# Attention with a ring of three PSUM pairs: the maximum's matmuls issued ahead of the score's in each step

### Which function is being tuned?

```python
# b = 8 sequences, t = 512 rows, 16 heads of 8 columns
scores = jnp.einsum('bhqd,bhkd->bhqk', q, k) / math.sqrt(D_HEAD)   # q, k after rotary embedding
probs = jax.nn.softmax(scores, axis=-1)
out = jnp.einsum('bhqk,bhkd->bhqd', probs, v)
out = jnp.transpose(out, (0, 2, 1, 3)).reshape(b, t, d)
return out @ w_out + b_out
```

### Which lines change?

In each step the maximum's pair of matmuls is issued ahead of the score's pair, and the turns of the ring are numbered to match: between the 16 maxima that run alone at the start and the 16 scores that run alone at the end, the maximum has the even turn and the score the odd one.

```diff
         def max_turn(at, n):
             i = at.u * PAIRS + n
-            return i if i < ALONE else ALONE + 2 * (i - ALONE) + 1
+            return i if i < ALONE else ALONE + 2 * (i - ALONE)

         def score_turn(at, n):
             i = at.u * PAIRS + n
-            return ALONE + (2 * i + 0 if i < LAST else LAST + i)
+            return ALONE + (2 * i + 1 if i < LAST else LAST + i)

         def wait_for_ring(pe, turn):
...
             elif before < ALONE + 2 * LAST:
                 i, second = divmod(before - ALONE, 2)
                 if second == 0:
+                    pe.wait_ge(row_max_done, ALONE + i + 1)
+                else:
                     pe.wait_ge(exp_done, i + 1)
-                else:
-                    pe.wait_ge(row_max_done, ALONE + i + 1)
...
+                        if (of := maximum_in(t, k // 2)) and k % 2:
+                            score_for_max(*of)
                         if now and k % 2:
                             score(now, k // 2)
-                        if (of := maximum_in(t, k // 2)) and k % 2:
-                            score_for_max(*of)
                         if past and k == COUNT:
```

### What did one profiled run look like?

How to read it: one execution, slowest core, us unless ns; L and a number is a source line. 1 busy time by engine, 2 the same in 40 slices (tenths; PEclk the granted TensorE clock), 3 DMA queues, 4 the chain that set the end, 5 groups by cost and what they waited for, 6 DMA issues and landing times. The chain is left out here.

```text
span 1212.7 us, 19840 instructions
## 1 busy us (share of the span) xinstructions
PE 876.4 (72%) x5072; PEld 495.4 (41%) x5073; DVE 809.0 (67%) x2266; ACT 572.3 (47%) x1085; POOL 403.7 (33%) x457
## 2 busy tenths in 40 slices
PE   2231999722688898889888988871899827579867
PEld 1120788600232333333333333320788714356534
DVE  5455666563587979897988788515566548467654
ACT  1001555460166656665666666631455415444446
POOL 4776466510201113231323131124666601021033
PEclk9999999955599989998999899855899958889979
DMA  9412333228163617271616160002332134211033
GB/s 223 76 52 71 88 87 85 67 88 140 29 105 78 124 45 131 62 135 39 121 44 107 44 107 11 27 19 53 81 89 86 64 110 125 61 36 53 27 111 106
DMA packets 117063, 97.15 MB, mean 80 GB/s; under 512 B 20608, under 2 KB 104576, under 8 KB 114944
## 3 DMA queue, kind: packets, MB, share of 16 engines
q1 hardware_dynamic: 108288, 78.20, 29.5%
q0 software_dynamic: 8704, 18.11, 4.9%
HBM read 54.50 MB, written 41.22 MB: 79 GB/s over the span
## 5 line engine op out<-in xcount | busy, mean ns | idle before, releaser
L1192 DVE TENSOR_REDUCE heads_row_max<-heads_ring_ps 128x2 f32<-128x1024 f32 x256 | 310.4, 1220 | 86.3 <-PE heads_ring_ps L973 85.6
L1118 ACT ACTIVATE heads_prob<-heads_ring_ps 128x1024 f32<-128x1024 f32 x256 | 257.2, 1023 | 154.9 <-PE heads_ring_ps L954 154.8
L973 PE MATMUL heads_ring_ps<-heads_kx,heads_qx 64*128 64x512 f32 x512 | 117.6, 458 | 59.0 <-ACT heads_prob L1118 32.9
L942 PE MATMUL heads_value_ps<-heads_prob,heads_vx 128*32 128x512 f32 x1024 | 147.4, 649 | 5.0 <-ACT heads_prob L1118 4.9
L954 PE MATMUL heads_ring_ps<-heads_qx,heads_kx 64*128 64x512 f32 x512 | 128.8, 505 | 7.2 <-DVE heads_row_max L1192 7.2
L954 PEld LDWEIGHTS heads_ring_ps<-heads_qx,heads_kx 64*128 64x128 f32 x512 | 50.0, 195 | 142.9 <-issue 88.3
L1356 POOL DMA_INDIRECT moe_b_sorted_x<-route_xn,route_at_now x64 | 66.8, 1043 | 110.7 <-DVE route_at_now L1486 81.3
L973 PEld LDWEIGHTS heads_ring_ps<-heads_kx,heads_qx 64*128 64x128 f32 x512 | 52.0, 198 | 93.2 <-ACT heads_prob L1118 44.5
L1765 POOL DMA_INDIRECT moe_a_sorted_y<-moe_a_expert_y,moe_a_expert_place x72 | 68.9, 958 | 49.8 <-issue 30.1
L1765 POOL DMA_INDIRECT moe_b_sorted_y<-moe_b_expert_y,moe_b_expert_place x72 | 68.8, 955 | 43.5 <-issue 29.3
L1356 POOL DMA_INDIRECT moe_a_sorted_x<-route_xn,route_at_now x64 | 65.7, 1027 | 31.8 <-issue 24.5
(11 more groups left out here) (309 smaller groups left out, 1886.6 us busy)
## 6 DMA issues: line engine op xcount, KB each, us to landing
heads_qx<-heads_spilled SPq DMA_DIRECT2D x64, 128.0 KB, 4.1
heads_kx<-heads_spilled SPq DMA_DIRECT2D x64, 128.0 KB, 6.0
heads_spilled<-heads_hi SPq DMA_DIRECT2D x48, 128.0 KB, 2.4
moe_a_expert_x<-moe_a_sorted_x SPq DMA_DIRECT2D x72, 66.0 KB
moe_b_expert_x<-moe_b_sorted_x SPq DMA_DIRECT2D x72, 66.0 KB, 1.8
heads_result<-moe_a_sorted_y SPq DMA_DIRECT2D x8, 512.0 KB, 4.7
heads_spilled<-heads_lo SPq DMA_DIRECT2D x32, 128.0 KB, 2.4
ffn_a_result<-moe_b_sorted_y SPq DMA_DIRECT2D x8, 512.0 KB, 4.2
```

The costliest lines, as they stand in the source:

```text
L942: last = nc.tensor.matmul(value_ps[32 * j:32 * j + 32, :], vx[at.par][:, c, 4 * g + j, :], prob[2 * (s % 2) + j // 2][:, j % 2, :], start= ...
L973: last = nc.tensor.matmul(ring_ps[max_turn(at, n) % 3][:, low, :], rows(qx[at.par], head)[:, tile * P:(tile + 1) * P], rows(kx[at.par], he ...
L1118: nc.scalar.activation(prob[n % 4][:], ring_ps[score_turn(now, n) % 3][:], ACT.Exp, scale=float(DH) ** -0.5).then_inc(exp_done, 1)
L1192: nc.vector.tensor_reduce(row_max[:, q, :, slot % 2, tile], ring_ps[max_turn(at, n) % 3][:], AX_X, ALU.max).then_inc(row_max_done, 1)
```

### How fast was the old version?

| | |
|---|---|
| median of 3 runs | 1212.64 us (1198.64 to 1216.89) |
| the profiled execution: its own time, and the span of its profile | 1214.52 us, 1212.7 us |
| TensorE (PE) matmuls busy | 876.4 us, 72% |
| VectorE (DVE) busy | 809.0 us, 67% |
| ScalarE (ACT) busy | 572.3 us, 47% |
| GpSimd (POOL) busy | 403.7 us, 33% |
| matmul pairs for the maxima: first to last start | 293.9 to 771.2 us |
| matmul pairs for the scores: first to last start | 327.8 to 801.6 us |

### What did the forecast say?

The prediction took TensorE's waits for the readers of the attention stage's PSUM pairs to decide the change: 12 + 6 - 10 = +8 us on 1212.64, so 1220 us, range 1194 to 1246.

### Did it help?

Slower: a run takes 1.9% more time than it did.

The changed kernel takes 1231.01 us (median of 4 runs, 1219.99 to 1236.69); the kernel before took 1208.55 us (median of 4, the three above and one of 1204.46; 1198.64 to 1216.89). The ratio is 1.0187, 95% interval 1.0135 to 1.024: slower, by 22.5 us; whether by more than 2% the interval leaves open. All ratios here leave out executions more than 1.5% above the fastest of the same kernel, while the medians are over all of them. The profiled execution of the changed kernel took 1236.69 us and its span is 1234.8 us, the longest of the four; that of the kernel before, 1214.52 us, is also above its median, and the two spans are 22.1 us apart.

The account below looks back on a forecast made before the run.

Parts of the forecast that it names:

- The swap of the tight turn: Attention stage's PSUM ring: the tight dependence moves from ScalarE's exponential, 1.023 us, to VectorE's reduction, 1.220 us.
- one step of slack against two: Score's pair waiting for VectorE's row maximum: 25.1 us in 34 cases with two steps; one step adds an estimated 6 us.
- The sum of the waits: Attention stage: 12 us for the longer reduction plus 6 us for less slack minus 10 us back, net +8 us.
- 40 us of waits that go: Maximum's pair waiting for the exponential: about 40 us in 61 cases over the whole stage disappear.
- 58 us that come in their place: Score's pair waits for the reduction instead: the 40 us replaced, 12 us for its longer time, 6 us for less slack.
- 10 us that come back: VectorE gets its pair about 0.34 us earlier each step and the next sequence's products come sooner: estimated 10 us back.
- Only waits change: Whole change: nothing is added or removed, so only the waits between engines differ.
- The other side, faster: Values' or projection matmuls already cover the reduction; two thirds of 40 us go unreplaced, about 1186 us; over 2% faster: 0.20.

### Why was the prediction right in kind and short in size?

The forecast was 1220 us, +8 us on the 1212.64 us then measured, with a range of 1194 to 1246 us; the kernel took 1231.01 us against 1208.55 us, +22.5 us. Direction and range held, the size did not.

**The main cause.** The score's matmul pair now waits for the row maximum of the step just before, on VectorE, where the maximum's pair used to wait for the exponential on ScalarE. The matmuls' wait for the row maximum rose from 7.2 to 51.2 us, their wait for the exponential fell from 32.9 to 2.0 us. A sequence (one of the eight that the stage takes one after the other) became 1.2 to 2.3 us longer by the order alone, where TensorE kept its full clock. Beyond that the clock fell to 1.2 GHz more often.

- **The swap of the tight turn: right.** The forecast had the tight wait move from the exponential to the reduction, the longer reader on the busier engine. With the reduction cut to half of the keys, 0.69 us instead of 1.22 us, the new order became the faster one, 1169.15 us against 1181.89 us. With the values put between the maximum's and the score's pair, the wait for the row maximum fell to 22.1 us and the kernel to 1213.57 us, at a mean granted clock as low as the change's (0.890 and 0.888).
- **What makes a turn tight.** The forecast counted one step of slack against two. Counted in turns the two orders are alike: every pair waits for the reader of the pair three turns back, and two pairs stand between. What differs is the other work in the gaps between steps: the tight wait spans one gap, the other two. The values' matmuls (1.06 us) fill every second gap, so they cover the tight wait in half of the steps; 67 of the change's 68 waits for the row maximum came in the other half.
- **The sum of the waits: near, in part by luck.** Forecast were 40 us of waits that go, 58 us that come in their place, and 10 us that come back, +8 us. On the matmuls 30.9 us went and 44.0 us came, +13.1 us, and the waits for VectorE's `by_cos` and `o` gave 6.7 us back, +6.4 us in all. Each of the three terms was too large, by three tenths to a half, and the errors cancelled. The 40 us came from the waits of weight loads, which overlap the matmuls: from 420 to 740 us the weight loads waited 26.5 us for the exponential before and still 23.2 us after. The new waits come from VectorE's other work more than from the 0.2 us by which the reduction is longer: the longest, 1.71 us, stands behind a normalisation of 2.07 us.
- **"Only waits change": the step that failed.** From the first maximum's pair to the end of the last score's, the stage took 23.6 us more (508.2 to 531.8 us). TensorE's idle time there grew by 7.8 us (73.4 to 81.2), close to the forecast; the other 15.8 us are longer busy time, for which the sum had no term. Part of that is the clock. In six of the eight sequences, compared one by one, the mean granted clock was 1.00 in three before and in two after, and as low as 0.90 after. An estimate from the first five of them in the two profiles: they took 314.68 us after (from 358.95 to 673.63) and 299.93 us before (355.86 to 655.79), 14.75 us more. At the full clock the first was 1.16 us longer, and the only later one (60.82 us) 1.89 us longer than the mean of the two of before; 1.16 + 4 x 1.89 = 8.7 us. The other 6 us are the clock. The sixth, at 0.94 in both, was 0.87 us longer. So about six tenths of the lengthening there are the longer sequence and four tenths the clock. Whole executions make the clock's part smaller: at a mean clock of 0.886 and 0.888 the changed kernel took 1231.0 us, and the kernel before, at 0.887 to 0.889, took 1209.55 to 1214.28 us (executions taken beside the kernel with the values moved), so 17 to 21 us of the loss stay where the clock is about the same. The longer sequence is the larger part; the split is no finer than that.
- **The clock's falls and the idle time.** In the 6 us after the copy of the values' projection TensorE was idle for 2.21 us in the change and 1.07 us before. A matmul product added there, whose result nobody reads, cut that to 0.88 us; five of six sequences then ran at the full clock, and the kernel with more work took 1222.64 us, 0.8% above the kernel before in place of 1.9%. The Trainium skill ("TensorE: Matmul & The Clock Gate", What's actually happening) says that the low clock is the default and activity releases it; the trace agrees in this stretch, with 0.74 granted right after the idle time and 1.00 there in most sequences once it was filled. Idle time does not decide alone: one sequence of the change had the same stretch and no fall, and one of the filled ones fell. The same product in the kernel before made it 0.5% slower; it cut the idle time there to 0.4 us, and four of six sequences still had a fall, later on.
- **The other side, faster:** the prediction's case was that the values' and projection matmuls cover the reduction. With the values in every second gap only, they don't in the other steps.

What stays open: a sequence at the full clock grew by more than the matmul waits in it account for (idle time from 58.55 - 51.52 = 7.03 to 60.82 - 52.32 = 8.50 us, the rest in busy time). The Trainium skill ("Perfetto Trace Analysis", Tensor Engine Instruction) says that the profile estimates the end of a matmul, so busy time isn't split further here; no run here shows that. Nor was it tried to keep the clock equal in both kernels, and why it falls in some sequences and not in others is not shown.

### What carries over to other kernels?

Where two readers share a ring and the turns alternate, both get the same number of turns; which of them is exposed depends on the feeding engine's other work between the two writers. The order of the two writers decides which reader has one gap of such work to hide behind and which has two; give the two to the reader that is longer or whose engine has other work. Look at which gaps the work really fills: here the values filled every second one, and the waits came in the others. And compare stretches at the same granted clock before explaining a difference of 1 or 2% by waits.

### What did the runs show of the hardware?

One unchanged kernel does not get the same clock each time: over 17 executions of the kernel before, the mean granted clock of TensorE over the span went from 0.887 to 0.905, and the time fell as it rose, from 1209.55 to 1214.28 us at 0.887 to 0.889 to 1196.67 to 1199.25 us at 0.904 and 0.905.

A small change of order went with a different granted clock within a stage in which TensorE was busy for over 80% of the time: falls in three of six sequences before, in four after. With the values' matmuls put between the score's and the maximum's pair in the kernel before, there was no fall in the six sequences, and that kernel took 1201.29 us although its sequences were longer than those of the kernel before at the full clock. TensorE was idle for only 2.21 of 6 us ahead of the fall shown, in waits of at most 1.71 us; and with the product added to the kernel before, the clock began to fall between 731.12 and 734.12 us after 9 us in which TensorE had been idle for 0.75 us. In the changed kernel one product of 1.12 us per sequence, without use, was worth more than it cost.
